# Walking the query tiles of a causal attention in the order 1, 4, 7, 8, 6, 5, 3, 2, 0 instead of 0 to 8

## What was changed

The loop over query tiles runs over positions n, and ORDER gives the tile at each position. Buffers that alternated with the tile's number alternate with the position. The chunks of the norm are taken in the order 2, 1, 0, each as soon as its last tile in the new order is done: after positions 4, 6 and 8 (before: after tiles 2, 5 and 8). The first scores need only the first chunk of queries and keys, all later ones need all three. A wait keeps the turned result of the tile before tile 8 out of bank 4 until tile 8's exponentials are done. The load of ScalarE's square root table stays at the last position, behind its exponentials.

```diff
         LAST = KB - 1
+        ORDER = (1, 4, 7, 8, 6, 5, 3, 2, 0)
+        CHUNK_ORDER = (2, 1, 0)
+        CHUNK_DONE = [max(ORDER.index(i) for i in range(BC * c, BC * c + BC)) for c in range(NCH)]
...
-        def scores_of(i, b):
+        def scores_of(n, b):
+            i = ORDER[n]
             if i < 4:
-                return ps[:, 2 * b + i % 2, 0:(i + 1) * P]
+                return ps[:, 2 * b + n % 2, 0:(i + 1) * P]
...
-            i, before = u // 2, sum((v // 2 + 4) // 4 for v in range(u))
+            i, before = ORDER[u // 2], sum((ORDER[v // 2] + 4) // 4 for v in range(u))
...
-                if i in (4, 7):
-                    squares([(i - 4) // BC], ahead=False)
+                for k in range(NCH - 1):
+                    if i == CHUNK_DONE[CHUNK_ORDER[k]] + 2:
+                        squares([k], ahead=False, order=CHUNK_ORDER)
             attended_copy(LAST)
-            squares([NCH - 1])
+            squares([NCH - 1], order=CHUNK_ORDER)
...
-                if c == 0:
+                k = CHUNK_ORDER.index(c)
+                if k == 0:
                     largest(0)
                     for n in range(NCH):
                         value_bias(n)
                     largest(1)
-                for i in range(BC * c + 1, min(BC * (c + 1) + 1, KB)):
+                for i in range(CHUNK_DONE[CHUNK_ORDER[k - 1]] + 2 if k else 1, min(CHUNK_DONE[c] + 2, KB)):
                     attended(i - 1)
                     if i < LAST:
                         largest(i + 1)
-                if c == NCH - 1:
+                if k == NCH - 1:
                     attended(LAST)
-                dve.wait_ge(o3_used, 2 * BC * (c + 1))
+                dve.wait_ge(o3_used, 2 * (CHUNK_DONE[c] + 1))
...
-            def scores3(i):
-                c = i // BC
-                pe.wait_ge(q3_used, c + 1)
-                pe.wait_ge(k3_used, NCH if i else 1)
-                if i >= 2:
-                    pe.wait_ge(p3_ready, 2 * (i - 2) + 2 if i < 4 else 2 * (i - 1) + 2)
+            def scores3(n):
+                i = ORDER[n]
+                pe.wait_ge(q3_used, NCH if n else i // BC + 1)
+                pe.wait_ge(k3_used, NCH if n else i // BC + 1)
+                if n and (i >= 4 or ORDER[n - 1] >= 4):
+                    pe.wait_ge(p3_ready, 2 * n)
+                elif n >= 2:
+                    pe.wait_ge(p3_ready, 2 * n - 2)
...
-                for j in range(i + 1):
+                for j in range(ORDER[i] + 1):
...
             def turn_attended(i):
                 pe.wait_ge(o3_copied, i + 1)
+                if ORDER[min(i + 1, LAST)] == LAST:
+                    pe.wait_ge(p3_ready, 2 * i + 4)
```

More of the change, by code:

```diff
@@ L291, in scores_rest, with probabilities, turned_probabilities @@
             return ps[:, 4, b * P:(b + 1) * P]
-        def probabilities(i, b):
-            return Gw[:, (2 * (i % 2) + b) * N:(2 * (i % 2) + b) * N + (i + 1) * P]
-        def turned_probabilities(i, b, j, m=1):
+        def probabilities(n, b):
+            return Gw[:, (2 * (n % 2) + b) * N:(2 * (n % 2) + b) * N + (ORDER[n] + 1) * P]
+        def turned_probabilities(n, b, j, m=1):
             at = (b * KB + j) * P
-            return (PTw if i % 2 else PRw)[:, at:at + m * P]
+            return (PTw if n % 2 else PRw)[:, at:at + m * P]
         def out3_channels(i):
@@ L471, in _, with squares @@
             norms = [0]
-            def squares(chunks=range(NCH), ahead=True):
+            def squares(chunks=range(NCH), ahead=True, order=tuple(range(NCH))):
                 if chunks[0] == 0 and ahead:
@@ L478, in squares @@
                     act.wait_ge(centred_ready, NCH * norms[0] + c + 1)
-                    nc.scalar.activation(chunk(T1, c), chunk(XC, c), ACT.Square).then_inc(squared, 1)
+                    nc.scalar.activation(chunk(T1, order[c]), chunk(XC, order[c]), ACT.Square).then_inc(squared, 1)
                 if chunks[-1] == NCH - 1:
@@ L717, in _, with expo @@
                 nc.scalar.activation(NF[:, c * CH:(c + 1) * CH], ps[:, 3 + c, 0:CH], ACT.Identity, bias=w("bq3"), scale=1.0).then_inc(q3_used, 1)
-            def expo(i, b):
-                u = 2 * i + b
+            def expo(n, b):
+                u = 2 * n + b
                 act.wait_ge(shift3_ready, u + 1)
-                if i >= 2:
+                if n >= 2:
                     act.wait_ge(pt3_ready, TURN_CHUNKS[u - 3])
                 bias = den3[:, 1, u:u + 1]
-                to, width = probabilities(i, b), min((i + 1) * P, 1024)
-                first = nc.scalar.activation(to[:, 0:width], scores_of(i, b), ACT.Exp, bias=bias, scale=SCALE, accum_out=den3[:, 2, u:u + 1])
-                if i == LAST:
+                to, width = probabilities(n, b), min((ORDER[n] + 1) * P, 1024)
+                first = nc.scalar.activation(to[:, 0:width], scores_of(n, b), ACT.Exp, bias=bias, scale=SCALE, accum_out=den3[:, 2, u:u + 1])
+                if ORDER[n] == LAST:
                     first = nc.scalar.activation(to[:, width:], scores_rest(b), ACT.Exp, bias=bias, scale=SCALE, accum_out=rest3[:, B + b:B + b + 1])
@@ L775, in _, with square_sum, statistics @@
             norms = [0]
-            def square_sum(c):
+            def square_sum(k, c):
                 q = slice(2 * BC * c, 2 * BC * (c + 1))
-                dve.wait_ge(squared, NCH * norms[0] + c + 1)
+                dve.wait_ge(squared, NCH * norms[0] + k + 1)
                 V.reduce_sum(st[:, 4, q], flat(T1)[:, q], AX.X).then_inc(variance_ready, 1)
-            def statistics(src, arrive=None):
-                for c in range(NCH):
+            def statistics(src, arrive=None, order=tuple(range(NCH))):
+                for k, c in enumerate(order):
                     q = slice(2 * BC * c, 2 * BC * (c + 1))
@@ L791, in statistics @@
                                            ALU.mult, ALU.add).then_inc(centred_ready, 1)
-                    if c:
-                        square_sum(c - 1)
-                square_sum(NCH - 1)
+                    if k:
+                        square_sum(k - 1, order[k - 1])
+                square_sum(NCH - 1, order[NCH - 1])
                 norms[0] += 1
@@ L810, in scaled, with layernorm @@
                 dve.wait_ge(norm_ready, NCH * (n + 1))
-            def layernorm(src, dst, n, arrive=None):
-                statistics(src, arrive)
+            def layernorm(src, dst, n, arrive=None, order=tuple(range(NCH))):
+                statistics(src, arrive, order)
                 inverse_root(st[:, 3, :])
@@ L1467, in largest @@
                 dve.wait_ge(s3_ready, i + 1)
-                if i == LAST:
+                if ORDER[i] == LAST:
                     link(V.tensor_reduce(rest3[:, 0:B], ps[:, 4, 0:B * P].rearrange("p (b n) -> p b n", b=B), AX.X, ALU.max))
@@ L1483, in attended @@
                 for b in range(B):
-                    V.scalar_tensor_tensor(H[:, i, b, :], ps[:, 4, b * D:(b + 1) * D], den3[:, 3, 2 * i + b:2 * i + b + 1], H[:, i, b, :],
+                    V.scalar_tensor_tensor(H[:, ORDER[i], b, :], ps[:, 4, b * D:(b + 1) * D], den3[:, 3, 2 * i + b:2 * i + b + 1], H[:, ORDER[i], b, :],
                                            ALU.mult, ALU.add).then_inc(o3_used, 1)
@@ L1503, in after_attention @@
                         largest(i + 1)
-                if c == NCH - 1:
+                if k == NCH - 1:
                     attended(LAST)
-                dve.wait_ge(o3_used, 2 * BC * (c + 1))
-            layernorm(flat(H), flat(X), 10, arrive=after_attention)
+                dve.wait_ge(o3_used, 2 * (CHUNK_DONE[c] + 1))
+            layernorm(flat(H), flat(X), 10, arrive=after_attention, order=CHUNK_ORDER)
             link(V.memset(flat(Z), 0.0))
@@ L1941, in scores3 @@
                     wide = min(512, L - at)
-                    outs = [scores_rest(b) if at == 1024 else scores_of(i, b)[:, at:at + wide] for b in range(B)]
+                    outs = [scores_rest(b) if at == 1024 else scores_of(n, b)[:, at:at + wide] for b in range(B)]
                     masked = at + wide == L
                     if at == 1024:
-                        pe.wait_ge(o3_used, 2 * (i - 1))
+                        pe.wait_ge(o3_used, 2 * (n - 1))
                     for b in range(B):
@@ L1984, in attend @@
                 pe.wait_ge(pt3_copied, TURN_CHUNKS[2 * i + 2])
-                for j in range(i + 1):
+                for j in range(ORDER[i] + 1):
                     for b in range(B):
-                        last = MM(ps[own[b], 7, 0:P], VT[:, j, b, :], turned_probabilities(i, b, j), start=j == 0, stop=j == i)
+                        last = MM(ps[own[b], 7, 0:P], VT[:, j, b, :], turned_probabilities(i, b, j), start=j == 0, stop=j == ORDER[i])
                 last.then_inc(o3_ready, 1)
```

## The computation

```python
def _L3_attn_ref(x, Wq, bq, Wk, bk, Wv, bv):
    q = jnp.einsum('btc,dc->btd', x, Wq) + bq
    k = jnp.einsum('btc,dc->btd', x, Wk) + bk
    v = jnp.einsum('btc,dc->btd', x, Wv) + bv
    scores = jnp.einsum('btd,bsd->bts', q, k) * x.shape[-1] ** (-0.5)
    scores = jnp.where(causal, scores, -jnp.inf)
    attn = jax.nn.softmax(scores, axis=-1)
    return jnp.einsum('bts,bsd->btd', attn, v)
...
h = h + _L3_attn_ref(_layernorm(h, axis=-1), ...)
h = h + _L3_ffn_ref(_layernorm(h, axis=-1), ...)   # 8 experts, top 2 by a router
```

## Where the time went without the edit

| what | value |
|---|---|
| time, median of 3 runs | 631.1 us (630.46 to 632.36) |
| the profiled execution | 631.09 us, span 629.3 us |
| TensorE busy | 388.4 us (62%) |
| VectorE busy | 431.8 us (69%) |
| ScalarE busy | 262.0 us (42%) |
| scores of the first tile begin | 502.72 us |
| the last tile's result is turned to tokens | 558.60 us |
| mixture of experts begins | 577.38 us |

### Profiler output for the unedited kernel

How to read it: one execution, slowest core, us unless ns; L and a number is a source line. 1 busy time by engine, 2 the same in 40 slices (tenths; PEclk the granted TensorE clock), 3 DMA queues, 4 the chain that set the end, 5 groups by cost and what they waited for, 6 DMA issues and landing times.

```text
span 629.3 us, 7210 instructions
## 1 busy us (share of the span) xinstructions
PE 388.4 (62%) x2295; PEld 217.8 (35%) x2296; DVE 431.8 (69%) x1075; ACT 262.0 (42%) x546; POOL 79.4 (13%) x54
## 2 busy tenths in 40 slices
PE   5995535838230034976044884897368678766997
PEld 2223335323020033424033663554122345544332
DVE  0888986997998965979975598996756455542000
ACT  2002224635832041643001785772445356732554
POOL 0000540310012000003000353552000000000000
PEclk9998655857756575997565798799669799966999
DMA  8900000000000000000000000000000000000001
GB/s 347 406 2 0 1 0 1 2 1 0 0 2 0 0 1 0 1 1 2 0 0 0 2 0 0 0 0 2 2 0 2 0 1 1 1 1 2 0 14 25
DMA packets 7343, 12.83 MB, mean 20 GB/s; under 512 B 4112, under 2 KB 4112, under 8 KB 6928
## 3 DMA queue, kind: packets, MB, share of 16 engines
q1 hardware_dynamic: 7312, 12.45, 5.2%
HBM read 11.84 MB, written 0.59 MB: 20 GB/s over the span
## 4 chain that ended last, share of the span: by engine, by line
PE 34%; DVE 21%; issue 9%; ACT 5%; POOL 3%; POOLq 0%; DVEq 0%; ACTq 0%
PE ps L1560 5%; PE ps L1833 4%; PE ps L1578 4%; DVE SA L1177 4%; POOL G L435 3%; DVE SA L1178 3%; PE ps L1538 2%; DVE SA L1180 2%; PE ps L1947 2%; PE ps L1744 2%; PE ps L1987 2%; PE ps L1735 1%; PE ps L1976 1%; DVE st L789 1%; PE ps L1896 1%
## 5 line engine op out<-in xcount | busy, mean ns | idle before, releaser
L511 ACT ACTIVATE G<-ps,weights_sb 128x384 f32<-128x384 f32 x96 | 50.3, 578 | 40.4 <-PE ps L1563 29.7
L1538 PE MATMUL ps<-weights_sb,X 128*128 128x128 f32 x63 | 15.2, 425 | 64.8 <-DVE X L809 64.8
L1560 PE MATMUL ps<-XF,weights_sb 64*128 64x384 f32 x192 | 47.3, 576 | 0.3 <-DVE st L1132 0.3
L1744 PE MATMUL ps<-weights_sb,SA 128*128 128x128 f32 x54 | 11.0, 356 | 55.3 <-DVE SA L1180 55.3
L479 ACT ACTIVATE T<-XC 128x384 f32<-128x384 f32 x27 | 14.0, 521 | 72.5 <-DVE XC L790 72.4
L1578 PE MATMUL ps<-G,weights_sb 128*64 128x384 f32 x192 | 42.5, 522 | 1.4 <-ACT G L511 1.4
L1833 PE MATMUL ps<-G 128*128 128x360 f32 x96 | 35.0, 508 | 10.8 <-POOL G L447 10.7
L1526 DVE TENSOR_TENSOR H<-ps,H 128x384 f32<-128x384 f32 x3 | 1.7, 558 | 49.7 <-PE ps L1585 49.7
L1538 PEld LDWEIGHTS ps<-weights_sb,X 128*128 128x128 f32 x63 | 12.5, 225 | 66.2 <-issue 43.3
L960 DVE TENSOR_TENSOR gam<-gam,digit_values 128x864 bf16<-128x864 bf16 (+1 forms) x30 | 32.8, 1137 | 0.0
L1807 PE MATMUL ps<-parts,ring 128*128 128x72 bf16 (+1 forms) x288 | 28.2, 251 | 4.4 <-ACT ring L651 4.0
(11 more groups left out here) (412 smaller groups left out, 977.6 us busy)
## 6 DMA issues: line engine op xcount, KB each, us to landing
gam<-gammaT SPq DMA_DIRECT2D x2, 2048.0 KB, 13.1
G<-edges SPq DMA_DIRECT2D x2, 1024.0 KB, 11.9
weights_sb<-weights SPq DMA_DIRECT2D x1, 1385.0 KB, 15.8
weights_sb<-weights SPq DMA_DIRECT2D x1, 955.5 KB, 13.2
weights_sb<-weights SPq DMA_DIRECT2D x1, 900.0 KB, 12.0
weights_sb<-weights SPq DMA_DIRECT2D x1, 867.0 KB, 12.2
out<-H SPq DMA_DIRECT2D x6, 96.0 KB, 1.8
XF<-xT SPq DMA_DIRECT2D x1, 512.0 KB, 4.2
```

The source lines that it names most:

```text
L511: nc.scalar.activation(held_hidden(n, b), hidden_bank(n, b), func, bias=bias[:, j:j + 1]).then_inc(g_ready[m], 1)
L1538: last = nc.tensor.transpose(ps[:, c, j * P:(j + 1) * P], blk(src, BC * c + j), ident)
L1560: last = MM(hidden_bank(n, b), w(w1, own[b])[:, j * P:(j + 1) * P], XF[own[b], at], start=True, stop=gate is None)
L1744: last = MM(ps[:, c, j * P:(j + 1) * P], x[:, at:at + P], m, start=i == 0, stop=i == len(pairs) - 1)
```

## On the chip

Change in run time: -0.4%.

The changed kernel takes 629.18 us (median of 20 runs, 627.33 to 630.79) against 631.46 us for the kernel before (median of 20 runs beside them, 630.19 to 633.88). The ratio is 0.996, with a 95% interval of 0.9948 to 0.9971: 2.3 us faster. The profiled execution took 629.64 us, with a span of 627.8 us.

The account below looks back on a forecast made before the run. The prediction took the attention's dependent steps to bound the kernel, everything behind waiting for the last tile's values. Its terms, 7.5 - 1.7 - 3.2 = 2.6 us less, gave 628.5 us, range 624.5 to 633.0 us.

Parts of the forecast that it names:

- the one named: Attention's end: the largest tile's 11.2 us without overlap give way to the smallest tile's 3.7 us.
- The start: Start of the attention: the second tile's turning begins at 509.4 instead of 507.65 us, giving back 1.7 us.
- The wait that was named: Second tile at the attention's start: its scores wait for both exponentials of the first tile; part of the 1.7 us.
- The steps: Seven steps from turning to turning between tiles: they lose their balance, 42.5 instead of 39.35 us, 3.2 us more.
- The end: Last tile, first turning to end of values: 3.7 us instead of 11.2 us, removing 7.5 us.
- The risk that was named: Attention's end: TensorE's clock falls, or ScalarE's copies delay each descending step by a further microsecond; 633.5 us; slower 0.20.

## Looking back

### Why the prediction was right, and what in it was off

- **The outcome.** A time of 628.5 us and a gain of 2.6 us were forecast; 629.18 us and 2.3 us were measured. The main cause is the one named: the attention no longer ends with its largest tile. From the last tile's first turning to the end of its values 11.23 us passed before and 2.34 us after. With only the smallest tile moved to the end and all others ascending, the kernel took 628.21 us, ratio 0.9948 to the kernel before, where the whole change had 0.9951 beside it. With the new order's unsorted middle but the largest tile last it took 635.99 us, ratio 1.0069.
- **The start: the right size for a partly wrong reason.** The forecast gave back 1.7 us, because the second tile has five key tiles and its scores wait for both exponentials of the first. From the first scores to the second tile's turning the traces have 4.93 us before and 6.50 us after: 1.57 us. The wait that was named held nothing up: the first tile's exponentials ended at 507.8 us, and TensorE was busy with other matmuls until the second tile's scores began at 508.04 us. Of the 1.57 us 1.37 come behind that, in the larger second tile itself: its scores take 1.35 instead of 0.70 us, and its turning waits 0.30 us for its exponentials.
- **The steps.** The forecast gave back 3.2 us for steps between tiles of unlike size, 42.5 instead of 39.35 us, with 8.8 us for the step from tile 8 to tile 6 and an unchanged 8.0 us for that from 7 to 8. Measured: 42.47 us in all, 8.62 us and 8.56 us, so the sum is closer than its parts. The reason given, that a large tile's values, copies and turning are paid when it leaves and a small follower has too little of its own to hide them, fits the steps but was not tried by itself. The unsorted middle has one merit that was not forecast: the chunk of the norm with tiles 6, 7 and 8 is done early. With only the smallest tile moved to the end, so that tile 8 is next to last, the norm's turning waited 5.37 us for VectorE after the attention, with the new order 4.33 us.
- **The end: the term that was mis-sized.** The forecast removed 7.5 us, with 3.7 us for the new last tile; the trace has 8.9 us and 2.34 us. A square and copies of ScalarE were priced at 0.9 us on that path, but the square runs beside the value matmuls (555.74 to 556.27 beside 556.00 to 556.44 us). The table load with its small instruction was priced at 1.5 us, but the load begins 0.24 us before the turning and runs on beside it; from the turning's end to ScalarE's first copy only 0.73 us pass (554.54 to 555.27). So the attention got 4.2 us shorter in the first pair of traces, where 2.6 us had been forecast.
- **Why the whole time shows less than 4.2 us.** The first trace of the kernel before was one with much low clock in its last tile: 36 value matmuls in 4.08 us at a granted clock of 0.50, that is 1.2 GHz, after TensorE had idled 2.6 us at a table load. In a second trace of the same kernel the same matmuls took 2.56 us, and its attention was 54.5 instead of 56.2 us long; in two traces of the changed kernel it was 52.0 us. The forecast took the 113 ns per matmul of one execution for the rule. Nor does the whole time gain what the attention gains from the clock: with 20 idle-filling transposes in the kernel before, the clock stayed at 1.00, the attention was 53.6 us long, and the whole kernel took 630.91 us, only 0.13% less (0.01 to 0.25%), no more than two sets of runs of the kernel before differ (ratio 1.0013). In that trace the clock was low for longer at the start of the experts (0.52 in their first 4 us, against 0.85 and 0.62 in the two plain traces), and they took 53.2 instead of 51.9 or 52.8 us; that the filling caused this is not shown. Against that trace the change is worth 2.5 us from the first scores to the end, 1.6 of them in the attention at the same clock and 0.8 in the experts at unlike clocks; that this fits the 2.3 us of the medians is therefore no proof. That the forecast number came so close owes something to luck: an end priced 1.4 us too long and a slow clock counted in full are two errors that offset each other.
- **The slow clock as the cause by itself.** It is not, though its exact share stays open: filling the idle time shortened the attention by 2.6 us against one plain trace and 0.9 us against the other, and the whole time by 0.13%, where the change gave 0.40%. With the table load moved out of the last tile's way, TensorE's idle time fell to 1.07 us and the attention to 53.5 us, but the time did not move (ratio 0.9992, 0.9975 to 1.0009). At full clock throughout, the largest tile's end still took 8.61 us.
- **The risk that was named.** A clock that falls while the small tiles come at the end did not occur: it was granted at 1.00 from 540 to 554 us in both traces of the changed kernel and fell about when the last tile's result was turned. Nor did ScalarE's copies hold up the descending steps by more than was counted: the seven steps took 42.47 us. On the clock the Trainium skill, in "TensorE: Matmul & The Clock Gate", Part 1, says that "the default state is throttled, and activity releases the throttle." The traces agree: the stretch with the idle time is granted 0.50 or 0.72, the one with the filled idle time 1.00.
- **The later start.** In the first pair of traces the attention began 2.4 us later after the change, which hid part of the gain in the profiled spans (629.3 and 627.8 us). With the old order the four traces began it at 502.7, 503.1, 504.2 and 505.1 us, with new orders at 504.9 to 506.3 us, with the same instructions ahead. The start goes with TensorE's granted clock from 500 to 504 us, in all eight traces: 0.99 where it began at 502.7 us, 0.69 where the changed kernel began at 505.1 us, 0.58 where it began at 506.3 us. So it is the clock of the execution that is seen there; whether the order has a part in it is not shown. Whole executions differ likewise: of the changed kernel's 20, the seven with a mean granted clock of 0.780 or more took 627.4 to 628.2 us, the other thirteen 627.3 to 630.8 us. The first pair of traces sets an execution at 0.780 (before) beside one at 0.772 (after).

### What to carry to other kernels

In a loop of dependent steps of unequal size, what stands last is paid without overlap: put the smallest step there, and compare the stretch from its first instruction to its last with what the present last step takes. Keep neighbours alike in size in between, unless a later stage profits from having the large ones early; here the plain ascending order with only the smallest tile moved to the end did as well as the unsorted one (628.21 and 629.05 us). Where the rows behind a term ran at the low clock, take a second trace before counting that term in full: the same kernel's attention differed by 1.7 us between two traces.

### What the runs showed of the hardware that was not expected

- One and the same kernel meets the low clock for different lengths in different executions, and this is worth 1 to 2 us in a stretch. The attention of the kernel before took 56.2 and 54.5 us in two traces, the experts 51.9 us with a granted clock of 0.85 in their first 4 us and 52.8 us with 0.62.
- A shorter stretch at the low clock need not shorten the kernel. Filling 2.6 us of idle time with 2.35 us of useless transposes shortened the attention from 54.5 or 56.2 to 53.6 us, and the experts behind it took 53.2 us in that trace, at a granted clock of 0.52 in their first 4 us; the whole time fell by 0.13%.
- A table load of ScalarE holds 1.28 us and no more: in the kernel after, the instruction before it ends at 553.84 us, the load begins at 553.86 us and the next instruction of ScalarE at 555.16 us. The Trainium skill, in "ScalarE: Activation LUTs", section "What ACT_TABLE_LOAD costs", gives about 1283 ns for the load, which the traces have too, and a drain of about 1380 ns besides, which these rows do not show.
